# A fused alignment, state-space and expert layer: distances kept by column block, reloaded in sixteen transfers, weight pieces begun at the fifth chunk

### Which function is being tuned?

```python
# x: (32, 64, 256), ctx_1024: (32, 256, 256); 256 ctx rows aligned to 64 rows of layernorm(x)
D = sqrt(maximum(aa + bb - 2.0 * ab, 0.0))                 # pairwise distances
R[i, j] = D[i, j] + min(R[i-1, j], R[i, j-1], R[i-1, j-1]) # dynamic time warping
# backtrack from the last corner to (0, 0) by argmin; add ctx rows along the path to the 64 rows
x = x + align
x = x + mamba2(layernorm(x))     # in-projection, convolution, scan, gate, norm_w, W_out
x = x + experts(layernorm(x))    # two of eight experts and a shared one
```

### Which lines change?

Distances are stored by column block (block, batch, row, 64 columns). After all 16 stores, SyncE reloads blocks 0 and 1 and ScalarE's queue blocks 2 and 3, in four quarters of 16 rows; the recurrence waits for one quarter at a time. The direct copies of the last two tiles are gone. Weight pieces run in chunks 4 to 17 (seven of them) and the other 19 after the recurrence; on TensorE a piece's matmul now stands ahead of the chunk's `combine`. The context loads of the next stage are spread between piece stores. The scaling of `w_out` by `norm_w` moves to ScalarE's programme of the next stage.

```diff
-    dist = nc.dram_tensor("distances", (NB, T, S), F32, kind="Internal").ap()
+    dist = nc.dram_tensor("distances", (BLOCKS, NB, T, BI), F32, kind="Internal").ap()
-    dist_rows = dist.rearrange("b j i -> (b j) i")
+    dist_rows = dist.rearrange("g b j i -> (b j) g i")
...
+            FIRST, AHEAD = 2, CHUNKS // 2 - 2
+            def in_programme(k):
+                return 2 * FIRST <= k < 2 * (FIRST + AHEAD)
...
-            def copy_rows(engine, n, blocks):
+            quarter = T // 4
+            def reload(engine, q, blocks):
                 for g in blocks:
-                    for b in range(PAIR):
-                        row = 32 * QUAD[g] + n * PAIR + b
-                        engine.dma_start(Dk[row:row + 1, CHUNK * g:CHUNK * g + T, :],
-                                         ds[T * b:T * b + T, n % 2, BI * g:BI * g + BI]).then_inc(dist_in[g], 16)
+                    first = CHUNK * g + quarter * q
+                    engine.dma_start(Dk[32 * QUAD[g]:32 * QUAD[g] + 32, first:first + quarter, :],
+                                     dist[g, :, quarter * q:quarter * q + quarter, :]).then_inc(dist_in[q], 16)
...
-            groups = ((0, 5), (5, 10), (10, NT - 2))
-            straight = NT - groups[-1][1]
...
# SyncE
-                        sp.dma_start(dist_rows[n * P:n * P + P, :], ds[:, n % 2, :]).then_inc(dist_out[n % 2], 16)
-                    def reload(first, end):
-                        for par in range(2):
-                            sp.wait_ge(dist_out[par], 16 * len(range(par, end, 2)))
-                        for g in range(BLOCKS):
-                            sp.dma_start(Dk[32 * QUAD[g] + PAIR * first:32 * QUAD[g] + PAIR * end, CHUNK * g:CHUNK * g + T, :],
-                                         dist[PAIR * first:PAIR * end, :, BI * g:BI * g + BI]).then_inc(dist_in[g], 16)
+                        sp.dma_start(dist_rows[n * P:n * P + P], ds[:, n % 2, :].rearrange("p (g i) -> p g i", g=BLOCKS)
+                                     ).then_inc(dist_out[n % 2], 16)
...
-                        if n < NT - straight:
-                            store(n)
-                        else:
-                            sp.wait_ge(a_root, n + 1)
-                            copy_rows(sp, n, range(BLOCKS) if n < NT - 1 else range(2))
-                        for first, end in groups:
-                            if n == end + (0 if end == NT - straight else 1):
-                                reload(first, end)
+                        store(n)
+                    for par in range(2):
+                        sp.wait_ge(dist_out[par], 16 * NT // 2)
+                    for q in range(4):
+                        reload(sp, q, range(2))
...
-                    sp.wait_ge(a_root, NT)
                     for e in range(E + 1):
                         load_expert(e)
...
-                        if c // 2 >= 1:
-                            store_piece(c // 2 - 1)
+                        if c // 2 >= FIRST:
+                            store_piece(c // 2 - FIRST)
                     look_ups(CHUNKS - 1, 1)
-                    store_piece(E)
-                    sp.wait_ge(up_out[0], 16 * (E + 1))
-                    for k in range(CR):
-                        sp.dma_start(cr[:, k], ctx_tiles[:, PAIR * k:PAIR * k + PAIR]).then_inc(ctx_in[k], 16)
-                    for i in range(E + 1, PIECES):
+                    for i in range(AHEAD, PIECES):
                         store_piece(i)
+                        if i == E + 2:
+                            sp.wait_ge(up_out[0], 16 * (E + 1))
+                        if i >= E + 2 and (i - E) % 3 == 2 and i < E + 2 + 3 * CR:
+                            k = (i - E - 2) // 3
+                            sp.dma_start(cr[:, k], ctx_tiles[:, PAIR * k:PAIR * k + PAIR]).then_inc(ctx_in[k], 16)
...
# VectorE
-                        if r == 0 and k < BLOCKS:
-                            v.wait_ge(dist_in[k], 16 * (len(groups) + straight * PAIR))
+                        if s % quarter == 0 and s < T:
+                            v.wait_ge(dist_in[s // quarter], 16 * BLOCKS)
...
# ScalarE
-                    act.wait_ge(a_root, NT)
-                    copy_rows(act, NT - 1, range(2, BLOCKS))
+                    for par in range(2):
+                        act.wait_ge(dist_out[par], 16 * NT // 2)
+                    for q in range(4):
+                        reload(act, q, range(2, BLOCKS))
...
-                        if k // 2 <= E:
-                            (upper_half, lower_half)[k % 2](k // 2)
+                        if in_programme(k):
+                            (upper_half, lower_half)[k % 2](k // 2 - FIRST)
                     carry(CHUNKS - 2)
-                    upper_half(E + 1)
-                    for i in range(E + 1, PIECES):
+                    upper_half(AHEAD)
+                    for i in range(AHEAD, PIECES):
...
-                    act.wait_ge(w_turned, 2)
-                    for c in range(CT):
-                        act.activation(w_out[:, c, :], w_out[:, c, :], ACT.Copy, scale=nw[:, c:c + 1])
                     act.activation(a_exp[:, :], a_exp[:, :], ACT.Exp)
...
# TensorE
                         if k >= 1:
                             differences(k - 1)
+                        if in_programme(k):
+                            (raw_part, upper_part)[k % 2](k // 2 - FIRST)
+                        if k >= 1:
                             combine(k - 1)
-                        if k // 2 <= E:
-                            (raw_part, upper_part)[k % 2](k // 2)
-                    raw_part(E + 1)
-                    for i in range(E + 1, PIECES):
+                    raw_part(AHEAD)
+                    for i in range(AHEAD, PIECES):
...
# ScalarE, next stage
                 act.activation(spare[:, :], eps1[:, :], ACT.Sqrt)
+                for c in range(CT):
+                    act.activation(w_out[:, c, :], w_out[:, c, :], ACT.Copy, scale=nw[:, c:c + 1])
                 root_1(slice(0, GT), 1)
```

More of the change, by code:

```diff
@@ L514, in _ @@
                         look_ups(c, 2)
-                        if c // 2 >= 1:
-                            store_piece(c // 2 - 1)
+                        if c // 2 >= FIRST:
+                            store_piece(c // 2 - FIRST)
                     look_ups(CHUNKS - 1, 1)
-                    store_piece(E)
-                    sp.wait_ge(up_out[0], 16 * (E + 1))
-                    for k in range(CR):
-                        sp.dma_start(cr[:, k], ctx_tiles[:, PAIR * k:PAIR * k + PAIR]).then_inc(ctx_in[k], 16)
-                    for i in range(E + 1, PIECES):
-                        store_piece(i)
+                    assert CHUNKS // 2 - FIRST == AHEAD
+                    for i in range(AHEAD, PIECES):
+                        store_piece(i)
+                        if i == E + 2:
[3 more added lines that the diff above has]
+                            sp.dma_start(cr[:, k], ctx_tiles[:, PAIR * k:PAIR * k + PAIR]).then_inc(ctx_in[k], 16)
                     for k in range(4):
@@ L817, in _ @@
                     turned = bank[3][:, :].rearrange("p (r c) -> p r c", c=32)
-                    act.activation(nw[:, :], turned[:, TAPS + 1, 0:CT], ACT.Copy).then_inc(w_turned, 1)
+                    act.activation(nw[:, :], turned[:, TAPS + 1, 0:CT], ACT.Copy)
                     act.activation(cw[:, :, :], turned[:, 0:TAPS, 0:CT].rearrange("p k c -> p c k"), ACT.Copy, scale=0.5)
```

### What does the profiler show before the change?

One profiled execution on the slowest core, in us unless ns is written; L12 is line 12 of the kernel. 1 busy time (PEld: TensorE's weight loads), 2 busy tenths in 40 slices (PEclk: granted clock), 3 DMA queues, 4 the chain that ended last, 5 costly groups with the idle time before them and its releaser, 6 DMA issues.

```text
span 870.6 us, 16171 instructions
## 1 busy us (share of the span) xinstructions
PE 739.9 (85%) x5740; PEld 583.8 (67%) x5740; DVE 644.0 (74%) x1346; ACT 440.5 (51%) x881; POOL 442.1 (51%) x379
## 2 busy tenths in 40 slices
PE   6860087757768998999999999989889999999998
PEld 4650055524546786678877788778668878878987
DVE  6740278879668889998799989798998797444342
ACT  4850078847435544356454555743446445555533
POOL 6000000000135676679867898677678968443443
PEclk9986599988979999999999999999999999999999
DMA  7777604456601411111111111111022121000000
GB/s 253 176 177 227 145 15 139 137 178 198 218 12 38 134 38 36 51 37 39 36 38 37 38 50 38 28 35 38 25 85 87 37 86 49 1 25 2 25 26 25
DMA packets 67082, 66.53 MB, mean 76 GB/s; under 512 B 13158, under 2 KB 56235, under 8 KB 66748
## 3 DMA queue, kind: packets, MB, share of 16 engines
q1 hardware_dynamic: 66396, 61.09, 24.6%
q10 hardware_dynamic: 608, 4.42, 1.5%
HBM read 51.15 MB, written 12.85 MB: 74 GB/s over the span
## 4 chain that ended last, share of the span: by engine, by line
PE 46%; DVE 18%; issue 6%; POOL 2%; ACT 2%; POOLq 0%; DVEq 0%; ACTq 0%
PE bank L1344 9%; PE bank L1133 7%; PE bank L1134 6%; PE bank L1135 6%; DVE d_acc L1937 4%; PE bank L1332 3%; PE bank L1276 3%; PE bank L1288 2%; DVE d_xc L1954 2%; DVE d_y L1974 2%; PE bank L1405 1%; PE bank L1406 1%; PE bank L1407 1%; DVE d_zs L1947 1%; PE bank L1154 1%
## 5 line engine op out<-in xcount | busy, mean ns | idle before, releaser
L1937 DVE SCALAR_TENSOR_TENSOR d_acc<-bank,cw,d_acc 128x504 f32<-128x504 f32 (+2 forms) x192 | 140.7, 733 | 40.7 <-ACT d_acc L1549 35.6
L1709 POOL TENSOR_TENSOR d_steps<-d_da_s,tri 128x1024 fp32r<-128x1024 f32 x64 | 125.0, 1954 | 24.3 <-DVE d_da_s L1899 24.3
L1344 PE MATMUL bank<-w_out,d_yg 128*128 128x256 f32 x512 | 128.2, 393 | 0.0
L1730 POOL TENSOR_TENSOR d_yg<-d_y,d_zs 128x512 f32<-128x512 f32 x64 | 84.1, 1314 | 85.1 <-DVE d_y L1974 85.0
L1696 POOL MEMSET d_gate<- 128x4 f32 x1 | 0.1, 109 | 205.2 <-POOLq L337 205.2
L1721 POOL TENSOR_TENSOR d_M<-d_decay,d_G 128x512 f32<-128x512 f32 x64 | 87.3, 1364 | 33.2 <-PE bank L1332 19.0
L1344 PEld LDWEIGHTS bank<-w_out,d_yg 128*128 128x128 f32 x512 | 92.5, 190 | 14.4
L1549 ACT ACTIVATE d_acc<-bank,cb,cw 128x512 f32<-128x512 f32 x64 | 49.7, 777 | 82.5 <-PE bank L1135 82.4
L1750 POOL TENSOR_TENSOR d_steps<-d_th,d_steps 128x256 fp32r<-128x256 f32 x72 | 53.0, 757 | 72.2 <-ACT d_steps L1645 70.2
L1740 POOL TENSOR_TENSOR d_accq<-d_accq,d_ysq 128x512 f32<-128x512 f32 x60 | 79.2, 1321 | 0.1
L1133 PE MATMUL bank<-XA,w_in 128*128 128x512 f32 x164 | 70.0, 427 | 10.9 <-DVE d_acc L1937 10.0
(11 more groups left out here) (315 smaller groups left out, 1852.9 us busy)
## 6 DMA issues: line engine op xcount, KB each, us to landing
cr<-in_ctx_dram SPq DMA_DIRECT2D x32, 512.0 KB, 5.3
d_w_tile<-w_low SPq DMA_DIRECT2D x64, 256.0 KB, 2.6
w_raw<-in_L_attn_W_in_dram ACTq DMA_DIRECT2D x2, 2128.0 KB, 13.3
w_low<-a_ct SPq DMA_DIRECT2D x16, 256.0 KB, 2.4
w_in<-e_pair SPq DMA_DIRECT2D x16, 256.0 KB, 3.7
e_pair<-a_ct SPq DMA_DIRECT2D x9, 256.0 KB, 2.5
X<-in_x_dram SPq DMA_DIRECT2D x4, 512.0 KB, 7.8
cr<-in_L_ffn_W_dram SPq DMA_DIRECT2D x16, 128.0 KB, 2.5
```

The source lines that it names most:

```text
L1344: mm = pe.matmul((p_o0, p_o1)[t // 2][:, half(t)], lhsT=yg[:, i % 2, P * t:P * t + P], rhs=w_out[:, c, :], start=(c == 0 and t % 2 == 0), ...
L1709: pool.tensor_tensor(steps[:, i % 2], da_s[:, g % 2, :, 2 * c:2 * c + 2].rearrange("p q (h o) -> p q h o", o=1).broadcast_to([P, 2 * GT, 2 ...
L1730: pool.tensor_tensor(yg[:, i % 2], y1[:, i % 2], zs[:, i % RING], ALU.mult).then_inc(sm["yg_done"], 1)
L1937: ins = v.scalar_tensor_tensor(a, p_x[:, :].rearrange(AL, t=T)[:, :, 0:T - back], cw[:, i % CT, k:k + 1], a, ALU.mult, ALU.add)
```

### How fast was the old version?

| what | before |
|---|---|
| time, median of three | 874.19 us |
| profiled execution: time / span | 872.41 us / 870.6 us |
| PE busy | 739.9 us (85%) |
| DVE busy | 644.0 us (74%) |
| ACT busy | 440.5 us (51%) |
| mean granted TensorE clock | 0.943 |
| last distance tile's clamp on DVE starts | 66.91 us |
| first slot of the recurrence starts | 98.29 us |
| backtrack's first instruction | 187.17 us |
| first instruction on TensorE of the next stage | 223.19 us |

### What was predicted before the run?

Up to about 223 us the kernel is one serial chain, whose end bounds the change. Terms of -8, -22, -5 and -2 sum to -37 us, or 837; with some given back, 840 us, range 828 to 858.

### Did it help?

Change in run time: -4.7%.

The kernel with the change takes 832.87 us (median of four executions, 831.75 to 834.95), the kernel before 873.83 us beside it; the ratio is 0.9534 (95% interval 0.9504 to 0.9565). That is 41.0 us less, inside the range of 828 to 858 us.

The account below looks back on a forecast made before the run.

Parts of the forecast that it names:

- The stall in the distance stage: Distance stage: VectorE idles 7.89 us because SyncE's reload delays the context load; removing the reload gives -8 us.
- The wait before the first slot: Before the recurrence's first row: VectorE's 30.9 us wait for the last distances becomes about 8 to 10 us, -22.
- The wait of 7.5 us: VectorE's wait for ScalarE's edge copy behind the first weight piece goes; expert loads may be late at fifth chunk, -5.
- The end of the stage: ScalarE finishes 2.3 us after VectorE; moving its output-weight scaling to a later idle stretch gives -2 us.
- The way to a slower time: Distance stage: 256-byte stores at 3.8 us each, tiles near 5.5 us, +45 against -29, 890 us; chance of slower 0.05.
- What busy transfer queues took back: Some of the summed gain is likely given back to busy transfer queues: 840 us instead of 837.

### Why was the prediction right, and which of its steps was not?

**The main cause.** The distances come back in one go behind the distance stage and ahead of the large weight load, instead of in three reloads, one inside the stage and one behind that load: the first slot of the recurrence starts 34.0 us earlier (64.33 instead of 98.29 us). And the weight pieces begin late enough for the recurrence to run while the expert weights are still on their way, so that the backtrack, too, begins 37.3 us earlier. Neither half does it alone. With the new reload and the pieces from the first chunk the kernel took 846.66 us (27.4 us less than the 874.06 us of before beside it), with the reload of before and the late pieces 858.42 us (15.6 us less); together the gain is 41.0 us. The two halves sum to 43.0 us, but each of these runs holds TensorE's new order and the moved scaling of the output weights as well, so what these gain is counted twice in that sum.

**The stall in the distance stage, -8 us: right, and larger.** The forecast held that the reload in the stage delays the context loads queued behind it on SyncE. Without it the last tile comes 10.38 us earlier (66.91 to 56.53 us); with the distances stored, reloaded and copied as before it came at 66.48 us again. Beside VectorE's 7.89 us of idle time the sum left out that the tile before was 0.9 us late as well, and that TensorE came back slowly: behind its own idle of 7.38 us, eight matmuls took 1.97 us at a granted clock of 0.50, where they take 1.09 us in the tiles around.

**The wait before the first slot, -22 us: right in size, wrong in one reason.** It fell from 30.9 to 7.3 us; from the last tile to the first slot the change gains 23.58 us. The forecast gave three reasons: no reload behind the weight load, one short reload, and rows of 4 KB. With the distances stored in rows again, so that the same sixteen reload transfers fetch 256-byte pieces, the first slot starts 5.28 us behind the issue of the reload instead of 4.83, and at 63.97 us instead of 64.33: the rows of 4 KB carry at most 0.5 us of this wait. With the weight load issued ahead of the reload the wait is 18.2 us, 10.9 us more, and there it is the last distance stores that are held beside the weight load, not the reload. How much of the 23.58 us the order carries, and how much the rest that was taken away with it (the row-by-row copies of the last two tiles, one queue instead of two, transfers to 8 or 10 partitions), was not divided further. In the traces transfers of 256-byte pieces moved 72 and 89 GB/s to 10 partitions each and 213 and 177 GB/s to 32. The Trainium skill ("DMA: Bandwidth & Descriptors", section "Why a DMA increments its semaphore by 16 and not by 1") says that a transfer uses the largest number of the 16 engines, up to all, that divides the slowest dimension on both sides: 10 engines for 10 partitions, 16 for 32. The rates go the way of that rule, but other traffic ran beside them, the faster reload was issued on two queues, and no run changed the partitions alone.

**The wait of 7.5 us, -5 us: this step failed.** The forecast let it go, with some of it left at the fifth chunk. It did not go: it moved there and measures 8.86 us. It had been a wait for the expert weights from the start, by way of ScalarE's edge copy and the first weight piece on TensorE, and these weights did not follow the first slot: their loads begin 32.1 us earlier, but the piece that needs the last of them starts only 18.2 us earlier (89.69 instead of 107.88 us). The recurrence is still 3.38 us shorter, for a reason that the sum did not hold: a weight piece on TensorE now stands ahead of the chunk's `combine`, the matmuls that turn ScalarE's signs into step codes, and fills the time in which TensorE waits for these signs (3.1 us in all, 14.0 before). The chunk takes 3.42 us instead of 3.76, and 14 chunks give 4.8 us, of which the longer wait takes 1.4. With that order alone put back, the pace was 3.76 us again, TensorE waited 14.1 us for the signs, and the backtrack began 5.1 us later.

**What the sum could not see.** It treated the start of the recurrence as what sets the end. After the change the landing of the expert weights does: with the weight load issued first, the first slot came 11.65 us later and the backtrack only 2.66 us later, since the wait of 8.86 us at the fifth chunk vanished. With the pieces from the ninth chunk that wait is off the path too, and the kernel took 824.39 us, against 832.87 us with the change; the backtrack began 7.2 us earlier.

**The end of the stage, -2 us: right in size, in part by luck.** ScalarE had ended last, 2.3 us behind VectorE; without the scaling of the output weights it is done 8.0 us ahead. Only 0.94 us of the 2.3 is gained at the end of the stage, because TensorE ends last now: its 24 `keep_warm` matmuls, behind an idle of 4.71 us, take 8.20 us at a mean granted clock of 0.68, where they took 5.87 us at full clock, and end at 184.40 us, 1.3 us behind VectorE. The other 1.53 us come in the first matmuls of the next stage, at a higher clock, which the forecast did not hold; it took the later stages for untouched. No run put the scaling back alone, so its part is read from the traces. The scaling (6.49 us) stands where ScalarE had been idle for 10.27 us and costs nothing there.

**The way to a slower time** (256-byte stores at 3.8 us each) did not come about. SyncE issues such a store in 0.37 us, and a store of whole rows in 0.34. A store landed in 3.4 us in the median, before in 3.9, beside a tile of 2.7 us, and no square root waited for one any more.

**The sum.** Forecast -8, -22, -5 and -2, in all -37; measured -10.38, -23.58, -3.38 and -2.47, in all -39.8 at the first statistics of the next stage. It comes out close because the first two terms, 4.0 us larger than forecast, cover the 1.6 us that the third one missed. What busy transfer queues took back, for which the forecast allowed 3 us, lies in that third term, as the late expert weights.

### What carries over to other kernels?

When a serial chain gets its input earlier, look for what it needs next and when that lands: the gain stops there, and moving the consumer back (by four chunks, 7.2 us at the backtrack here) can pay as well as moving the producer forward. Background work that shares an in-order engine with the chain belongs where that engine waits anyway, not behind the step that releases the chain. A bulk load on one queue held small transfers on another here (the first slot came 11.65 us later when the bulk load was issued first), so issue the urgent ones first.

### What did the runs show of the hardware that was not expected?

The same ten matmuls at the start of the next stage took 4.15 us before and 2.60 us after. Before, TensorE had been idle for 3.74 us ahead of the stage and the granted clock was 0.66 in the stretch that holds them; after, it had been idle for 0.51 us and the clock was full (1.00, against the lower level of 0.50). In the six other kernels the idle was 0.51 us too, and the ten matmuls took 2.59 or 2.60 us. TensorE's timeline, before and after:

```profile
213.58 5.87 PE L226 MATMUL bank<-w_in,later 128*128 128x512 f32 x24
223.19 0.37 PE L1141 MATMUL bank<-Hd,ones 32*128 32x512 f16 x1 [3.74 <-POOL d_gate L1696]
...
223.72 4.15 PE L1126 MATMUL bank<-w_in,later 128*128 128x512 f32 x10
```

```profile
176.20 8.20 PE L226 MATMUL bank<-w_in,later 128*128 128x512 f32 x24 [4.71 <-DVE a_xt L683]
184.91 0.37 PE L1136 MATMUL bank<-Hd,ones 32*128 32x512 f16 x1 [0.51 <-POOL d_gate L1693]
...
185.44 2.60 PE L1121 MATMUL bank<-w_in,later 128*128 128x512 f32 x10
```

Busy time by stretch, before and after (stretch, its length, busy us of PE, PEld, DVE, ACT and POOL, granted clock, DMA share, GB/s):

```profile
223.00:228.00 5.00, 4.80 (x13) 3.20 (x14) 2.82 (x4) 1.43 (x2) 2.82 (x2) 0.66 0.76 238
```

```profile
184.80:188.00 3.20, 3.09 (x13) 1.97 (x14) 2.34 (x4) 3.19 (x7) 2.75 (x1) 1.00 0.59 171
```

So the earlier end of ScalarE's work at the barrier gave 0.94 us in waiting, and a clock that no longer fell gave 1.53 us more.

Small transfers beside a large load on another queue are held at their issue, too: in the changed kernel the expert loads of 128 KB, which take SyncE 0.4 to 0.5 us each when the queues are free, took up to 5.68 us while ScalarE's weight load was running. With the weight load issued 5.4 us earlier and 17 us ahead of the expert loads, none of them held SyncE for more than 2.37 us.

```profile
68.57 5.68 SPq L482 DMA_DIRECT2D cr<-in_L_ffn_W_dram  x1
```
